# Two top-k selections laid out flat on 128 partitions, with the next bisection threshold prepared while TensorE adds up the counts

## The chip, the cores and the metric

The kernel runs on one core of a Trainium2 chip. The metric is the device time of one execution in microseconds; lower is better. The engines are named as the profile names them: PE is TensorE (PEld its weight loads), DVE is VectorE, ACT is ScalarE, POOL is GpSimd, and SP is SyncE, which here issues DMA transfers.

## The reference

The model works on a graph of 100,000 nodes with 64 features and 25,000 edges. A six-block graph U-Net is followed by three more aggregation layers, each added to its input and layer-normalised. What the change touches is the pooling of the U-Net, which keeps the best half and then the best quarter of the U-Net's nodes by score:

```python
def pool(di, x, src, dst, ew, emask, k):
    w = pool_w[di]
    score = jax.nn.relu(x @ w / jnp.linalg.norm(w))
    topv, perm = jax.lax.top_k(score, k)
    xk = x[perm] * topv[:, None]
    ...
for i in range(1, DEPTH + 1):
    k = int(math.ceil(RATIO * n_cur))
    x, src, dst, ew, emask, perm = pool(i - 1, x, src, dst, ew, emask, k)
    ...
```

`top_k` breaks ties by the lower index, so that the kept set is exact: all nodes above the k-th largest score, and of the nodes that tie with it those that come first.

## The kernel before

The nodes lie in 98 dense chunks of 1,024 nodes (`DCH`, `NODES`). The rows that edges touch lie apart as 25,088 edge slots (`EP`), which are 98 rows of 256 (`EROW`). The U-Net runs block by block; each engine's program walks through the same stages, and a barrier closes each stage. After block 0 and after block 1 a barrier, the function `top_k(0)` or `top_k(1)`, and another barrier follow. No other work is placed between these two barriers.

In `top_k` the scores and helper arrays lie in nine blocks `BLK` of the tile SCR. Each has 98 partitions and 1,536 columns (`NB`): 1,024 dense nodes, 256 edge slots, and 256 more slots that are not counted. SP loads the scores from DRAM and helper arrays (`bulk_keep`: which slots are valid, the node numbers, and for the second selection the first one's keys and choice), 98 rows each.

DVE then finds the k-th largest key by bisection over its bits, in the function `kth`. One iteration of its loop does this, with T1 a tile of four columns (value so far, trial value, bit as an integer, bit as a float):

- L1693 or L1695: trial = value so far plus the bit (float add in the loops over node numbers, integer OR in the loops over score bits),
- L1697: over 1,280 columns (`NC1`) count per partition the keys that reach the trial value, into CNT. The profile shows it as TENSOR_SCALAR_CACHE_REDUCE and a short DVE_READ_ACCUMULATOR,
- L1413 on PE: one matmul with a matrix of ones adds the 98 counts up and gives the sum to all partitions of pH,
- L1700: flag = the bit if the sum reaches k, else 0,
- L1703 or L1705: value so far takes the flag in,
- L1706, L1707: the bit is halved, as an integer and as a float.

The semaphore `bis` counts these six DVE steps, and each waits for the count of the step that it needs; `bis_pe` counts the matmuls. `CALL_BITS` gives 31 and 18 iterations for the first selection (score bits, then node numbers among ties) and 31, 31 and 18 for the second, 129 in all. Around each loop stand whole-block operations of 1,536 columns (L1715 to L1735), and behind the last loop L1738 to L1741 make the mask M_ of kept nodes. L1746 makes F_, mask times score; in the second selection two PE transposes of M_'s edge part (L1420) make `KEPT2`. Only then does DVE signal SP (`to_sp`), which stores F_, M_ and in the first selection two more `bulk_keep` blocks, waits for all of it and enters the barrier.

In the setup of the program SP stores two blocks of `bulk_keep` (L962, L963) ahead of the lookup table.

Of the kernel before, what the change touches and what calls it, by code (L numbers as in the profile page):

```python
# [55 lines left out]
NC1 = NODES + EROW  # L56
STEPS = 2 * (BLOCKS - 2)
assert ECH % UN == 0 and DCH == 2 * ECH and EROW == 2 * P and LAST % 8 == 0


def build(nc, x, src, dst, edge_attr, edge_weight, w1, b1, w2, b2, pool_w, r_w1, r_b1, r_w2, r_b2, out):
    with ExitStack() as ctx:
# [29 lines left out]
        BK = dram("bulk_keep", [4, DCH, NB])  # L92
# [49 lines left out]
        BLK = [SCR[0:DCH, i * NB:(i + 1) * NB] for i in range(9)]  # L142
# [56 lines left out]
        kinds_in = sem("kinds_in")  # L199
# [14 lines left out]
        pool_step, hot_ready, hot_used, bis, bis_pe = (sem(n) for n in ("pool_step", "hot_ready", "hot_used", "bis", "bis_pe"))  # L214
# [626 lines left out]
        SP_PREP = 45  # L841
        TOPK_DMAS = (14, 17)
        BITS = 31
        PLACE_BITS = 18
        CALL_BITS = [BITS, PLACE_BITS, BITS, BITS, PLACE_BITS]
        R_D, R_DP, R_DN, R_S, R_W, R_DF, R_DPF, R_DNF, R_SF, R_TAIL, R_E, R_T1, R_T2, R_DEG = range(14)

# [75 lines left out]
        def _(sp):  # L923
# [38 lines left out]
            sp.dma_start(BK[0], VB).then_inc(sp_in, 16)  # L962
            sp.dma_start(BK[1], NIDB).then_inc(sp_in, 16)  # L963
# [32 lines left out]

            def top_k(n):
                S_, V_, NID_, K2_, SEL_ = BLK[0], BLK[1], BLK[2], BLK[3], BLK[4]
                sp.dma_start(S_[:, 0:NODES], SD[n].rearrange("d g n -> d (g n)")).then_inc(sp_in, 16)
                for g, at in ((1, NODES), (0, NODES + EROW)):  # L1000
                    sp.dma_start(S_[:, at:at + EROW], SE[n, g].rearrange("(r h) -> r h", h=EROW)).then_inc(sp_in, 16)
                sp.dma_start(V_, BK[0]).then_inc(sp_in, 16)
                sp.dma_start(NID_, BK[1]).then_inc(sp_in, 16)
                if n == 1:
                    sp.dma_start(K2_, BK[2]).then_inc(sp_in, 16)
                    sp.dma_start(SEL_, BK[3]).then_inc(sp_in, 16)
                sp.wait_ge(to_sp, 5 + n)
                M_, F_ = BLK[5], BLK[6]

                def put(tile, dense, layers):  # L1010
                    for r in dense:
                        sp.dma_start(DROWS[r * DCH:(r + 1) * DCH].rearrange("d g n -> d (g n)"), tile[:, 0:NODES]).then_inc(sp_in, 16)
                    for r in layers:
                        for g, at in ((1, NODES), (0, NODES + EROW)):
                            sp.dma_start(ROWS[r, g].rearrange("(r h) -> r h", h=EROW), tile[:, at:at + EROW]).then_inc(sp_in, 16)
                if n == 0:
                    put(F_, [1], [2])
                    put(M_, [], [M1_ROW, 10])
                    sp.dma_start(BK[2], S_).then_inc(sp_in, 16)
                    sp.dma_start(BK[3], M_).then_inc(sp_in, 16)  # L1020
                else:
                    put(F_, [0], [4])
                    put(M_, [], [M2_ROW, 6, 8])
                    sp.dma_start(KINDS.rearrange("d g n -> d (g n)"), BLK[8].bitcast(BF16)[:, 0:NODES]).then_inc(sp_in, 16)
                sp.wait_ge(sp_in, 16 * (SP_PREP + 2 + TOPK_DMAS[0] + (TOPK_DMAS[1] if n else 0)))

# [289 lines left out]
        def _(pe):  # L1316
# [84 lines left out]
            def add_up(h):  # L1401

                pe.wait_ge(to_pe, h)
                nc.tensor.matmul(pH[0:DCH, 0:1], ONES[0:DCH, 0:DCH], CNT[0:DCH, :], start=True, stop=True).then_inc(from_pe, 1)

            def top_k(n):
                h = 12 + (0 if n == 0 else 1)
                for s in range(2 if n == 0 else 3):
                    call = s + (0 if n == 0 else 2)
                    before = sum(CALL_BITS[:call])  # L1410
                    with pe.Fori(0, CALL_BITS[call]) as i:
                        pe.wait_ge(bis, i * 6 + (before * 6 + 2))
                        nc.tensor.matmul(pH[0:DCH, 0:1], ONES[0:DCH, 0:DCH], CNT[0:DCH, :], start=True, stop=True).then_inc(bis_pe, 1)  # L1413
                    if s < (1 if n == 0 else 2):
                        add_up(h + s)
                if n == 1:

                    pe.wait_ge(to_pe, h + 2)
                    for half in range(2):
                        ins = nc.tensor.transpose(pY[:, half * DCH:(half + 1) * DCH], BLK[5][:, NODES + half * P:NODES + (half + 1) * P],  # L1420
                                                  IDENT[0:DCH, 0:DCH])
                    ins.then_inc(from_pe, 1)
# [66 lines left out]
        def _(v):  # L1489
# [189 lines left out]
            def kth(call, keys, k, dest):  # L1679

                bits = CALL_BITS[call]
                before = sum(CALL_BITS[:call])
                whole = bits == PLACE_BITS
                link(nc.vector.memset(T1I[0:DCH, 0:1], 0))
                link(nc.vector.memset(T1I[0:DCH, 2:3], 1 << (bits - 1)))
                link(nc.vector.memset(T1[0:DCH, 3:4], float(1 << (bits - 1))))
                with v.Fori(0, bits) as i:
                    g = i * 6 + before * 6  # L1690
                    v.wait_ge(bis, g)
                    if whole:
                        tt(T1[0:DCH, 1:2], T1[0:DCH, 0:1], T1[0:DCH, 3:4], ALU.add).then_inc(bis, 1)  # L1693
                    else:
                        tt(T1I[0:DCH, 1:2], T1I[0:DCH, 0:1], T1I[0:DCH, 2:3], ALU.bitwise_or).then_inc(bis, 1)  # L1695
                    v.wait_ge(bis, g + 1)
                    ts(BLK[6][:, 0:NC1], keys[:, 0:NC1], T1[0:DCH, 1:2], 0.0, ALU.is_ge, ALU.add, accum_out=CNT[0:DCH, :]).then_inc(bis, 1)  # L1697
                    v.wait_ge(bis_pe, i + before + 1)
                    flag = FLAG[:, :].bitcast(F32) if whole else FLAG[:, :]
                    ts(flag[0:DCH, :], pH[0:DCH, 0:1], k, T1[0:DCH, 3:4], ALU.is_ge, ALU.mult).then_inc(bis, 1)  # L1700
                    v.wait_ge(bis, g + 3)
                    if whole:
                        tt(T1[0:DCH, 0:1], T1[0:DCH, 0:1], flag[0:DCH, :], ALU.add).then_inc(bis, 1)  # L1703
                    else:
                        tt(T1I[0:DCH, 0:1], T1I[0:DCH, 0:1], FLAG[0:DCH, :], ALU.bitwise_or).then_inc(bis, 1)  # L1705
                    ts(T1I[0:DCH, 2:3], T1I[0:DCH, 2:3], 1, None, ALU.logical_shift_right).then_inc(bis, 1)  # L1706
                    ts(T1[0:DCH, 3:4], T1[0:DCH, 3:4], 0.5, None, ALU.mult).then_inc(bis, 1)  # L1707
                v.wait_ge(bis, (before + bits) * 6)
                link(copy(dest, T1[0:DCH, 0:1]))

            def top_k(n):
                S_, V_, K3_, K2_, SEL_, M_, F_, CK, TIE = BLK
                kt = lambda i: KTH[0:DCH, i:i + 1]
                v.wait_ge(sp_in, 16 * (SP_PREP + 2 + (5 if n == 0 else TOPK_DMAS[0] + 7)))
                link(ts(S_, S_, NRM[0:DCH, n:n + 1], 0.0, ALU.mult, ALU.max))  # L1715
# [4 lines left out]
                link(ts(K3_, K3_, -1.0, float(1 << 17), ALU.mult, ALU.add))  # L1720
                link(nc.vector.memset(kt(0), float(N // 2 if n == 0 else N // 4)))
                at, call = 0, 0 if n == 0 else 2
# [3 lines left out]
                for s, key in enumerate(keys):  # L1726
                    link(tt(CK, key, gate, ALU.mult))
                    link(stt(out=CK, in0=gate, scalar=1.0, in1=CK, op0=ALU.subtract, op1=ALU.add))
                    kth(call + s, CK, kt(2 * s), kt(2 * s + 1))
                    if s < len(keys) - 1:  # L1730

                        link(ts(F_[:, 0:NC1], CK[:, 0:NC1], kt(2 * s + 1), 0.0, ALU.is_gt, ALU.add, accum_out=CNT[0:DCH, :]))
                        ready(h + s)
                        link(tt(kt(2 * s + 2), kt(2 * s), pH[0:DCH, 0:1], ALU.subtract))
                        link(ts(TIE, CK, kt(2 * s + 1), None, ALU.is_equal))  # L1735
                        gate = TIE
                last = len(keys) - 1
# [94 lines left out]
```

## Time and profile before

| what | value |
|---|---|
| time, median of 3 runs | 8652.56 us (8652.08 to 8657.81) |
| the profiled execution: time, span | 8656.69 us, 8654.8 us |
| PE busy | 6626.7 us, 77% of the span |
| PEld busy | 3263.8 us, 38% |
| DVE busy | 4545.1 us, 53% |
| ACT busy | 3050.2 us, 35% |
| POOL busy | 4474.5 us, 52% |
| granted TensorE clock, mean | 0.882 of full speed |

The span runs from the first to the last instruction of the profiled execution; its time is 1.9 us longer than its span. Busy shares are means over all stages of the program, and the stages have different limits: a share says nothing on one stage.

### The profile page before, as it was taken

What the parts mean: (1) busy time and instruction counts of PE and PEld (TensorE: products, weight loads), DVE (VectorE), ACT (ScalarE), POOL (GpSimd) and SP (SyncE); (2) the same over time, 40 slices, a digit from 0 to 9 for tenths busy, and PEclk for the clock granted to TensorE, in tenths of its full rate; (3) what the DMA queues carried; (4) which work ended last, traced back from release to release, by engine and by line L of the source; (5) the groups of instructions that cost most, each with busy time, mean ns of one, the idle gap of its engine ahead of it and who ended that gap; (6) DMA issues with size and microseconds to landing.
All of it is one profiled execution on the core that took longest, in us unless ns stands there. A gap on an engine that the chain in (4) does not pass through costs nothing.

```text
span 8654.8 us, 123623 instructions
## 1 busy us (share of the span) xinstructions
PE 6626.7 (77%) x23020; PEld 3263.8 (38%) x23020; DVE 4545.1 (53%) x7133; ACT 3050.2 (35%) x6766; POOL 4474.5 (52%) x5110
## 2 busy tenths in 40 slices
PE   5677757743999714999999999998699767767963
PEld 1122223311433212444444444444444443345652
DVE  6623343146543376667667667543666642056652
ACT  0033322311434301444444444433334444345741
POOL 0177738721644202656568768765070567712556
PEclk9899979965999856999999999999799879977985
DMA  0144433205654205445456556543345544344531
GB/s 22 33 135 137 137 103 83 59 22 149 174 154 123 85 0 147 115 120 148 118 120 161 123 126 161 117 94 75 95 107 127 133 126 119 106 131 155 178 115 39
DMA packets 1469397, 968.22 MB, mean 112 GB/s; under 512 B 1042668, under 2 KB 1170262, under 8 KB 1468928
## 3 DMA queue, kind: packets, MB, share of 16 engines
q1 hardware_dynamic: 766360, 554.22, 23.3%
q10 hardware_dynamic: 577370, 277.38, 11.1%
q0 software_dynamic: 125440, 134.09, 8.5%
q8 instruction: 82, 1.34, 0.1%
q14 instruction: 145, 1.19, 0.0%
HBM read 673.85 MB, written 292.73 MB: 112 GB/s over the span
## 4 chain that ended last, share of the span: by engine, by line
PE 48%; issue 17%; POOL 17%; DVE 10%; DMA 2%; SPq 2%; ACT 1%; DVEq 1%; POOLq 1%; ACTq 0%
POOL SCR L398 12%; PE pDH L583 6%; PE pDY L594 6%; PE pY L440 5%; PE pH L431 5%; PE pH L432 4%; PE pGA L413 2%; PE pSC L583 2%; PE pA L348 2%; POOL LKR L398 2%; PE pSE L594 2%; POOL out L1177 1%; DVE SA L328 1%; PE pDH L487 1%; PE pSE L638 1%
## 5 line engine op out<-in xcount | busy, mean ns | idle before, releaser
L398 POOL DMA_INDIRECT SCR<-sums,IST x2744 | 2855.7, 1041 | 1471.1 <-issue 1319.5
L385 POOL COPY IST<-SUMI 128x4 int32 (+1 forms) x784 | 205.8, 263 | 1426.9 <-SPq L230 609.0
L452 ACT ACTIVATE sH<-pH,WED 128x512 f32<-128x512 f32 x588 | 404.2, 687 | 1344.8 <-PE pY L440 1328.6
L602 DVE SCALAR_TENSOR_TENSOR SCR<-pDY,SCR 128x512 f32<-128x512 f32 x560 | 418.1, 747 | 818.7 <-PE pDY L594 816.9
L348 PE MATMUL pA<-IDENT,SA 64*128 64x64 f32 x3528 | 448.2, 256 | 468.5 <-DVE SA L328 270.4
L457 DVE SCALAR_TENSOR_TENSOR X<-pY,WED,X 128x512 f32 (+1 forms) x588 | 439.8, 748 | 673.8 <-PE pY L440 667.9
L413 PE MATMUL pGA<-IDENT,SCR 128*128 128x128 f32 x2940 | 484.2, 291 | 337.6 <-DMA SCR<-sums,IST 251.5
L589 ACT ACTIVATE sDH<-pDH,SCR 128x512 f32<-128x512 f32 x560 | 384.9, 687 | 891.6 <-PE pDH L583 743.7
L583 PE MATMUL pDH<-SCR 128*128 128x512 f32 x1120 | 626.5, 642 | 75.4 <-DVE SCR L602 25.0
L431 PE MATMUL pH<-X,WED 128*128 (+1 forms) x1176 | 634.4, 622 | 30.2 <-ACT sGA L446 29.0
L413 PEld LDWEIGHTS pGA<-IDENT,SCR 128*128 128x128 f32 x2940 | 378.6, 150 | 728.1 <-issue 727.3
L594 PE MATMUL pDY<-sDH,SCR 128*128 128x512 f32 x1120 | 618.1, 634 | 8.3 <-ACT sDH L589 7.9
L432 PE MATMUL pH<-sGA,WED 128*128 128x512 f32 x1176 | 613.9, 604 | 0.0
L440 PE MATMUL pY<-sH,WED 128*128 128x512 f32 x1176 | 603.5, 595 | 6.0 <-DVE X L457 5.3
L348 PEld LDWEIGHTS pA<-IDENT,SA 64*128 64x128 f32 x3528 | 324.1, 156 | 731.9 <-issue 731.9
L328 DVE TENSOR_TENSOR_SCAN SA<-SCR,SA,X 64x512 f32<-64x512 bf16 x343 | 437.4, 1275 | 287.0 <-ACT X L1276 222.9
L506 DVE SCALAR_TENSOR_TENSOR SCR<-pDY,WDD,SCR 128x512 f32<-128x512 f32 x196 | 147.0, 750 | 778.0 <-PE pDY L495 778.0
L328 DVE TENSOR_TENSOR_SCAN SA<-SK,SA,ZT 64x512 f32<-64x512 bf16 x392 | 500.8, 1278 | 74.4 <-DVE ZT L320 70.7
L398 POOL DMA_INDIRECT SCR<-sums_and_attrs,IST x392 | 383.2, 978 | 117.5 <-issue 92.1
L398 POOL DMA_INDIRECT SCR<-in_x,IST x392 | 371.2, 947 | 123.3 <-issue 116.7
L446 ACT ACTIVATE sGA<-pGA 128x512 f32<-128x512 f32 x588 | 347.5, 591 | 239.3 <-PE pGA L413 238.5
L365 ACT ACTIVATE SAT<-pA 128x256 f32<-128x256 f32 x343 | 130.4, 380 | 764.6 <-PE pA L348 764.5
(277 smaller groups left out, 11573.5 us busy)
## 6 DMA issues: line engine op xcount, KB each, us to landing
SCR<-edge_factors SPq DMA_DIRECT2D x980, 128.0 KB
SCR<-dense_and_x_cols SPq DMA_DIRECT2D x394, 256.0 KB, 2.8
dense_and_x_cols<-SCR ACTq DMA_DIRECT2D x392, 256.0 KB, 2.8
sums<-SAT ACTq DMA_DIRECT2D x735, 128.0 KB
SCR<-sums SPq DMA_DIRECT2D x735, 128.0 KB
SCR<-dense_factors SPq DMA_DIRECT2D x396, 128.0 KB
SCR<-sums,IST POOLq DMA_INDIRECT x2744
SK<-keep_row SPq DMA_DIRECT2D x539, 64.0 KB
```

The costliest lines, as they stand in the source:

```text
L328: nc.vector.tensor_tensor_scan(SA[0:C, SLOT[u], :], factors(p, u)[0][0:C, :], data, SA[0:C, SLOT[u - 1], COLS - 1:COLS], ALU.mult, ALU.add ...
L348: ins = nc.tensor.transpose(pA[:, t * C:(t + 1) * C], SA[0:C, SLOT[u], t * P:(t + 1) * P], IDENT[0:C, 0:C])
L398: pool.indirect_dma_start(dest(u, t), None, table, bass.IndirectOffsetOnAxis(IST[:, u, n, t:t + 1], 0)).then_inc(rows_in[u], 16)
L413: ins = nc.tensor.transpose(pGA[:, t * P:(t + 1) * P], GA[:, u, t, :, :].rearrange("p g f -> p (g f)"), IDENT[:, :])
L431: nc.tensor.matmul(pH[:, :], WE[:, 0, :], X[:, cols(kk, u)], start=True, stop=False)
L432: nc.tensor.matmul(pH[:, :], WE[:, 1, :], sGA[:, :], start=False, stop=True).then_inc(eh_ready, 1)
L440: nc.tensor.matmul(pY[:, :], WE[:, 2, :], sH[:, :], start=True, stop=True).then_inc(ey_ready, 1)
L452: nc.scalar.activation(sH[:, :], pH[:, :], ACT.Relu, bias=BE[:, 0:1]).then_inc(eh_relu, 1)
L457: nc.vector.scalar_tensor_tensor(out=X[:, cols(kk, u)], in0=pY[:, :], scalar=BE[:, 1:2], in1=X[:, cols(kk, u)], op0=ALU.add, op1=ALU.add). ...
L583: nc.tensor.matmul(PDH[h][:, :], CW[:, s, 0:P], CX[:, h, :], start=True, stop=True).then_inc(dh_ready[h], 1)
L594: nc.tensor.matmul(PDY[h][:, :], CW[:, s, P:2 * P], SDH[h][:, :], start=True, stop=True).then_inc(dy_ready[h], 1)
L602: nc.vector.scalar_tensor_tensor(out=COUT[:, h, :] if last else CX[:, h, :], in0=PDY[h][:, :], scalar=CW[:, s, 2 * P + 1:2 * P + 2], in1=C ...
```

## The change

The arrays of the top-k stage are taken as flat lists and cut into 128 pieces in place of 98 rows: 784 dense nodes (`DROW`), 196 edge slots and 196 uncounted slots (`FROW`) on each partition, 1,176 columns (`NBP`) in all, of which 980 are counted (`NC1`). The arrays in DRAM keep their bytes, with `bulk_keep` split in three flat parts. So a block takes three transfers where it took one, and more transfers are issued: 9 in place of 5 and 15 in place of 7 for the loads (`TOPK_LOADS`), 13 in place of 10 for the stores of the first selection, and four more in the setup.

In the loop the trial value itself is kept. While PE adds up, DVE forms SHORT, the trial value with its bit taken out and the next lower bit put in (one XOR with SWAP, which holds two neighbouring bits), and shifts SWAP by one. The flag then goes into SHORT, and that is the next trial value. Node numbers get 2^23 added, so that the integer operations serve them too. PE waits on a semaphore of its own, `counted`.

Behind the last loop SP is signalled twice: once when M_ is there, and once when F_ is. In the second selection the edge part of M_ comes back from DRAM as 98 rows (`KROWS`) for the transposes, behind a wait of SP for the six edge stores.

```diff
-NC1 = NODES + EROW
+DROW = DCH * NODES // P
+FROW = EP // P
+NBP = DROW + 2 * FROW
+NC1 = DROW + FROW
...
-        BLK = [SCR[0:DCH, i * NB:(i + 1) * NB] for i in range(9)]
+        BLK = [SCR[:, i * NBP:(i + 1) * NBP] for i in range(9)]
+        KROWS = SCR[0:DCH, 9 * NBP:9 * NBP + EROW]
...
-        SP_PREP = 45
-        TOPK_DMAS = (14, 17)
+        SP_PREP = 49
+        TOPK_LOADS = (9, 15)
+        TOPK_DMAS = (22, 25)
...
-            sp.dma_start(BK[0], VB).then_inc(sp_in, 16)
-            sp.dma_start(BK[1], NIDB).then_inc(sp_in, 16)
+            for n, tile in enumerate((VB, NIDB)):
+                for part, (at, width) in zip(bulk_parts(n), ((0, NODES), (NODES, EROW), (NODES + EROW, EROW))):
+                    sp.dma_start(part.rearrange("(r h) -> r h", h=width), tile[:, at:at + width]).then_inc(sp_in, 16)
...
+            def bulk_load(tile, n):
+                for part, (at, width) in zip(bulk_parts(n), PARTS):
+                    sp.dma_start(tile[:, at:at + width], flat(part)).then_inc(sp_in, 16)
...
                 if n == 0:
+                    put(M_, [], [M1_ROW, 10])
+                    bulk_save(S_, 2)
+                    bulk_save(M_, 3)
+                    sp.wait_ge(to_sp, 6)
                     put(F_, [1], [2])
-                    put(M_, [], [M1_ROW, 10])
-                    sp.dma_start(BK[2], S_).then_inc(sp_in, 16)
-                    sp.dma_start(BK[3], M_).then_inc(sp_in, 16)
                 else:
+                    put(M_, [], [M2_ROW, 6, 8])
+                    sp.wait_ge(sp_in, 16 * (before + 6))
+                    sp.dma_start(KROWS, ROWS[M2_ROW, 1].rearrange("(r h) -> r h", h=EROW)).then_inc(kept_in, 16)
+                    sp.wait_ge(to_sp, 8)
                     put(F_, [0], [4])
-                    put(M_, [], [M2_ROW, 6, 8])
...
-                        pe.wait_ge(bis, i * 6 + (before * 6 + 2))
-                        nc.tensor.matmul(pH[0:DCH, 0:1], ONES[0:DCH, 0:DCH], CNT[0:DCH, :], start=True, stop=True).then_inc(bis_pe, 1)
+                        pe.wait_ge(counted, i + (before + 1))
+                        nc.tensor.matmul(pH[:, 0:1], ONES[:, :], CNT[:, :], start=True, stop=True).then_inc(bis_pe, 1)
...
-                    g = i * 6 + before * 6
+                    g = i * 5 + before * 5
                     v.wait_ge(bis, g)
-                    if whole:
-                        tt(T1[0:DCH, 1:2], T1[0:DCH, 0:1], T1[0:DCH, 3:4], ALU.add).then_inc(bis, 1)
-                    else:
-                        tt(T1I[0:DCH, 1:2], T1I[0:DCH, 0:1], T1I[0:DCH, 2:3], ALU.bitwise_or).then_inc(bis, 1)
-                    v.wait_ge(bis, g + 1)
-                    ts(BLK[6][:, 0:NC1], keys[:, 0:NC1], T1[0:DCH, 1:2], 0.0, ALU.is_ge, ALU.add, accum_out=CNT[0:DCH, :]).then_inc(bis, 1)
+                    ts(BLK[6][:, 0:NC1], keys[:, 0:NC1], TRIAL, 0.0, ALU.is_ge, ALU.add, accum_out=CNT[:, :]).then_inc(counted, 1)
+                    tt(SHORTI, TRIALI, SWAPI, ALU.bitwise_xor).then_inc(bis, 1)
+                    ts(SWAPI, SWAPI, 1, None, ALU.logical_shift_right).then_inc(bis, 1)
                     v.wait_ge(bis_pe, i + before + 1)
...
+                    ts(FLAG[:, :], pH[:, 0:1], k, BIT, ALU.is_ge, ALU.mult).then_inc(bis, 1)
                     v.wait_ge(bis, g + 3)
...
+                    tt(TRIALI, SHORTI, FLAG[:, :], ALU.bitwise_or).then_inc(bis, 1)
+                    ts(BIT, BIT, 0.5, None, ALU.mult).then_inc(bis, 1)
...
+                v.sem_inc(to_sp, 1)
+                link(tt(F_, M_, S_, ALU.mult))
                 if n == 1:
+                    link(tt(BLK[8].bitcast(BF16)[:, 0:DROW], M_[:, 0:DROW], SEL_[:, 0:DROW], ALU.add))
+                v.sem_inc(to_sp, 1)
+                if n == 1:
+                    v.wait_ge(kept_in, 16)
                     ready(h + 2)
                     link(copy(KEPT2[:, :].rearrange("p (r h) -> p h r", h=2), pY[:, 0:2 * DCH].rearrange("p (h r) -> p h r", h=2)))
```

The first place is DVE's loop over the 31 score bits in the first selection. T is the tile T1, and the brackets name the semaphore that the row waits for. This stands there before:

```order
L1695 TENSOR_TENSOR T<-T 98x1 [waits bis]
L1696 REGISTER_ALU
L1697 TENSOR_SCALAR SCR,CNT<-SCR,T 98x1280 [waits bis]
L1698 REGISTER_ALU
L1700 TENSOR_SCALAR FLAG<-pH,KTH,T 98x1 [waits bis_pe]
L1701 REGISTER_ALU
L1705 TENSOR_TENSOR T<-T,FLAG 98x1 [waits bis]
L1706 TENSOR_SCALAR T<-T 98x1
L1707 TENSOR_SCALAR T<-T 98x1
L1689 REGISTER_ALU
L1689 COMPARE_AND_BRANCH
```

The same loop of the changed kernel, on DVE again:

```order
L1724 TENSOR_SCALAR SCR,CNT<-SCR,T 128x980 [waits bis]
L1725 TENSOR_TENSOR T<-T 128x1
L1726 TENSOR_SCALAR T<-T 128x1
L1727 REGISTER_ALU
L1728 TENSOR_SCALAR FLAG<-pH,KTH,T 128x1 [waits bis_pe]
L1729 REGISTER_ALU
L1730 TENSOR_TENSOR T<-T,FLAG 128x1 [waits bis]
L1731 TENSOR_SCALAR T<-T 128x1
L1721 REGISTER_ALU
L1721 COMPARE_AND_BRANCH
```

The count now opens the iteration. Two one-column operations stand between it and the wait for PE, where none stood; two stand behind the flag, where three stood.

The second place is SP behind the second selection's last loop, where the results are stored. Before:

```order
L1012 DMA dense_factors<-SCR 98x1024 [waits to_sp]
L1015 DMA edge_factors<-SCR 98x256 x8
L1024 DMA dense_kinds<-SCR 98x1024
L794 UNCONDITIONAL_BRANCH [waits sp_in,phase_ends]
L794 ISA
```

The same place on SP in the changed kernel:

```order
L1038 DMA edge_factors<-SCR 128x196 [waits to_sp]
L1038 DMA edge_factors<-SCR 128x196 x5
L1051 DMA SCR<-edge_factors 98x256 [waits sp_in]
L1038 DMA edge_factors<-SCR 128x196 [waits to_sp]
L1038 DMA edge_factors<-SCR 128x196
L1040 DMA dense_factors<-SCR 128x784
L1054 DMA dense_kinds<-SCR 128x784
L799 UNCONDITIONAL_BRANCH [waits sp_in,phase_ends]
L799 ISA
```

Six edge stores moved to the front, a load that waits for them came in behind them, and the stores of F_ moved behind that load.

## Rows read from the trace of the kernel before

**Rows 1.** Busy us by stretch: PE, PEld, DVE, ACT, POOL, PEclk, DMA share, GB/s.

```profile
1835.00:1925.00 90.00, 14.67 (x60) 12.12 (x60) 67.73 (x211) 0.00 (x0) 0.00 (x0) 0.50 0.00 0
3006.00:3260.00 254.00, 39.65 (x162) 32.77 (x162) 191.76 (x574) 0.00 (x0) 0.00 (x0) 0.50 0.00 0
3420.00:3450.00 30.00, 30.00 (x88) 13.86 (x88) 16.77 (x22) 13.00 (x26) 23.89 (x28) 1.00 0.43 102
4000.00:5000.00 1000.00, 935.29 (x2927) 427.34 (x2926) 653.95 (x804) 441.99 (x1111) 691.08 (x746) 0.97 0.55 132
```

**Rows 2.** Timeline, one iteration: start, duration, instruction, idle before and its releaser.

```profile
1839.51 0.16 DVE L1695 TENSOR_TENSOR T<-T 98x1 int32<-98x1 int32 x1
1839.70 1.55 DVE L1697 TENSOR_SCALAR_CACHE_REDUCE SCR<-SCR,T 98x1280 f32<-98x1280 f32 x1
...
1841.31 0.49 PE L1413 MATMUL pH<-CNT,ONES 98*98 98x1 f32 x2 [2.52 <-DVE SCR L1697]
1841.84 0.28 DVE L1700 TENSOR_SCALAR FLAG<-pH,KTH,T 98x1 int32<-98x1 f32 x1 [0.58 <-PE pH L1413]
1842.15 0.16 DVE L1705 TENSOR_TENSOR T<-T,FLAG 98x1 int32<-98x1 int32 x1
1842.23 0.15 DVE L1706 TENSOR_SCALAR T<-T 98x1 int32<-98x1 int32 x1
1842.29 0.14 DVE L1707 TENSOR_SCALAR T<-T 98x1 f32<-98x1 f32 x1
1842.52 0.16 DVE L1695 TENSOR_TENSOR T<-T 98x1 int32<-98x1 int32 x1
```

**Rows 3.** Timeline: L1707 in the first and the 31st iteration of a loop.

```profile
1836.24 0.14 DVE L1707 TENSOR_SCALAR T<-T 98x1 f32<-98x1 f32 x1
...
1926.66 0.14 DVE L1707 TENSOR_SCALAR T<-T 98x1 f32<-98x1 f32 x1
```

**Rows 4.** Groups by line and shape on DVE: busy us, mean ns of one.

```profile
L1697 DVE TENSOR_SCALAR_CACHE_REDUCE SCR<-SCR,T 98x1280 f32<-98x1280 f32 x129 | 199.4, 1546 | 4.6
...
L1727 DVE TENSOR_TENSOR SCR<-SCR 98x1536 f32<-98x1536 f32 x5 | 8.8, 1758 | 0.2
...
L1720 DVE TENSOR_SCALAR SCR<-SCR 98x1536 f32<-98x1536 f32 x2 | 1.9, 960 | 0.1
...
L1745 DVE TENSOR_TENSOR SCR<-SCR 98x1024 bf16<-98x1024 f32 x1 | 1.2, 1224 | 0.0
...
L1604 DVE TENSOR_SCALAR X<-X 98x1024 f32<-98x1024 f32 x1 | 0.7, 694 | 0.0
```

**Rows 5.** Timeline, setup: a matmul with all 128 rows and columns of ones.

```profile
52.06 0.56 PE L1324 MATMUL pSC<-SMALL,ONES 128*128 128x4 f32 x2 [52.06 <-DVEq L1520]
52.66 0.16 DVE L1522 COPY SMALL<-pSC 128x2 f32<-128x2 f32 x1 [0.80 <-PE pSC L1324]
```

**Rows 6.** DMA queue of SP, packets, MB: first load of the selection.

```profile
q1 hardware_dynamic: 560, 1.81, 42.4%
```

**Rows 7.** The same of the second selection's load.

```profile
q1 hardware_dynamic: 784, 3.01, 57.8%
```

**Rows 8.** One us of that load; columns as in Rows 1.

```profile
2984.00:2985.00 1.00, 0.00 (x0) 0.00 (x0) 0.00 (x0) 0.00 (x0) 0.00 (x0) 0.50 0.81 246
```

**Rows 9.** DMA queue of SP as in Rows 6: stores behind the first selection.

```profile
q1 hardware_dynamic: 1008, 2.21, 57.8%
```

**Rows 10.** Timeline behind the first selection, to the next stage's first instruction.

```profile
1994.00 1.76 DVE L1746 TENSOR_TENSOR SCR<-SCR 98x1536 f32<-98x1536 f32 x1
...
2006.87 0.18 POOL L385 COPY IST<-SUMI 128x4 int32<-128x4 int32 x1 [203.58 <-SPq L230]
```

**Rows 11.** The same behind the second selection.

```profile
3271.02 0.59 PE L1420 MATMUL pY<-IDENT,SCR 98*128 98x98 f32 x2 [9.40 <-DVEq L1676]
...
3275.51 3.89 SPq L1015 DMA_DIRECT2D edge_factors<-SCR  x8
...
3282.83 0.50 SPq L294 DMA_DIRECT2D SCR<-keep_row  x1
```

More of the change, by code:

```diff
@@ L91, in build @@
         KINDS = dram("dense_kinds", [DCH, 2, COLS], BF16)
-        BK = dram("bulk_keep", [4, DCH, NB])
+        BK = dram("bulk_keep", [4, DCH * NB])
         X = sb("X", [P, EP])
@@ L995, in stages, with flat, bulk_save @@
                 return [(0, rows)] + ([(2, lambda kk, u, c: sums_sp(sp, sums_behind(b, m), kk, u))] if fused else [])
+            def flat(a):
+                return a.rearrange("(r h) -> r h", r=P)
+            def bulk_load(tile, n):
+                for part, (at, width) in zip(bulk_parts(n), PARTS):
+                    sp.dma_start(tile[:, at:at + width], flat(part)).then_inc(sp_in, 16)
+            def bulk_save(tile, n):
+                for part, (at, width) in zip(bulk_parts(n), PARTS):
+                    sp.dma_start(flat(part), tile[:, at:at + width]).then_inc(sp_in, 16)
@@ L1004, in top_k @@
+                for g, (at, width) in ((1, PARTS[1]), (0, PARTS[2])):
+                    sp.dma_start(S_[:, at:at + width], flat(SE[n, g])).then_inc(sp_in, 16)
+                bulk_load(V_, 0)
+                bulk_load(NID_, 1)
                 if n == 1:
-                    sp.dma_start(K2_, BK[2]).then_inc(sp_in, 16)
-                    sp.dma_start(SEL_, BK[3]).then_inc(sp_in, 16)
-                sp.wait_ge(to_sp, 5 + n)
+                    bulk_load(K2_, 2)
+                    bulk_load(SEL_, 3)
@@ L1403, in add_up @@
                 pe.wait_ge(to_pe, h)
-                nc.tensor.matmul(pH[0:DCH, 0:1], ONES[0:DCH, 0:DCH], CNT[0:DCH, :], start=True, stop=True).then_inc(from_pe, 1)
+                nc.tensor.matmul(pH[:, 0:1], ONES[:, :], CNT[:, :], start=True, stop=True).then_inc(from_pe, 1)
             def top_k(n):
@@ L1677, in ready, with kth @@
                 v.wait_ge(from_pe, h - 2)
-            def kth(call, keys, k, dest):
+            def kth(call, keys, k, dest, base):
                 bits = CALL_BITS[call]
                 before = sum(CALL_BITS[:call])
[L1685 to L1688, printed above, removed]
+                TRIAL, SHORT, SWAP, BIT = (T1[:, i:i + 1] for i in range(4))
+                TRIALI, SHORTI, SWAPI = (T1I[:, i:i + 1] for i in range(3))
+                link(nc.vector.memset(TRIALI, base | 1 << (bits - 1)))
+                link(nc.vector.memset(SWAPI, 3 << (bits - 2)))
+                link(nc.vector.memset(BIT, float(1 << (bits - 1))))
@@ L1701, in kth @@
                     v.wait_ge(bis, g + 3)
[L1702 to L1707, printed above, removed]
```

60 lines of the change are left out of this document (29 added, 31 removed).

## The prediction

> **What bounds the kernel now.** I read the busy time by stretch first, since the program runs stage behind stage and a mean share over all of it says nothing on one. In the loops of the two selections DVE is busy 68 of 90 us and 192 of 254 us, PE 15 and 40; ACT, POOL and the DMA engines do nothing [rows 1]. So nothing else is there for the selections to hide behind: what leaves their chain of work leaves the program, microsecond for microsecond.
>
> The timeline then gives that chain [rows 2]. One iteration goes, from start to start: trial value to count 0.19 us, count to matmul 1.61, matmul to flag 0.53, flag to the value's update 0.31, two halvings 0.07 each, and 0.23 from the last halving over the loop's branch to the next trial value. That adds up to 3.01, and 30 iterations of one loop took 1926.66 - 1836.24 = 90.42 us, 3.014 each [rows 3]. The reader is to see two things there: DVE stands idle for 0.58 us while PE adds up, and the one-column operations cost their 0.07 to 0.19 us each at either end of the count, where nothing covers them. The code asks for 129 iterations, some 389 us of 8,655.
>
> **The change part by part, the loop.** (1) The count covers 980 columns in place of 1,280. The changed operation takes 1546 ns [rows 4]; the trace has no second width of it. Operations with two tensor inputs go from 1758 ns at 1,536 columns to 1224 at 1,024, 1.04 ns a column; those with one go from 960 to 694, 0.52 a column [rows 4]. At 1.04, 1,280 columns are 1,331 ns with 215 left as a fixed part, much like the 160 that L1727 leaves; at 0.52 the fixed part would be 880, which no other row has. So I take 300 x 1.04 = 0.313 us. The ends are 300 x 0.52 = 0.156 and, if all of it shrinks with the width, 1546 x 300/1280 = 0.362.
>
> (2) The trial value no longer precedes the count: 0.19 us [rows 2]. Its stand-in (SHORT) and the shift run behind the count, where DVE idled 0.58 us. They need about 0.07 from start to start and 0.15 for the last, some 0.25 us with a start-up; 0.3 us of the gap is left, so they cost nothing. With that cover gone they would cost 0.14 to 0.25 an iteration.
>
> (3) One halving fewer stands behind the update: 0.07 [rows 2]. The ends are nothing, if the loop's branch sets that time, and 0.14, if one instruction fewer shortens the branch's part as well.
>
> (4) The matmul takes 128 rows and columns of ones where it took 98. The nearest row is a 128x128 matmul with four columns in the setup: 0.60 us from its start to DVE's next instruction, against 0.53 [rows 2, 5]. I take +0.06 for one column. The ends are nothing and 0.49 x 30/98 = 0.15. PE waits for the count as it did before, by another semaphore; nothing else is queued behind that wait.
>
> Per iteration: -0.313 - 0.19 - 0.07 + 0.06 = -0.513, so a period of 2.50 us, and 129 x 0.513 = 66.2 us less.
>
> **Around the loops.** Whole-block operations go from 1,536 to 1,176 columns: 360 x 1.04 = 0.375 us for one with two tensors, 0.187 for one with one [rows 4]. Ahead of M_ the first selection has six and four of them, the second twelve and five, and three more counts save 0.313 each: 18 x 0.375 + 9 x 0.187 + 0.94 = 9.4 us. Three matmuls outside the loops cost +0.2.
>
> The loads: the first selection loads 1.81 MB in 560 packets by five transfers, the second 3.01 MB in 784 by seven [rows 6, 7]. Both come to 112 packets a transfer, 98 rows and 14 more. I read the 14 as one closing packet for each DMA engine in use: 14 engines of 16 with seven rows each. The share of 0.81 at 246 GB/s [rows 8] is near 14/16 = 0.875. Since 128 rows divide into 16 times eight, I take the rate 16/14 higher: the bytes take 7.4 and 12.2 us at 246 GB/s, and an eighth of both is 2.4 us less. The ends are nothing and twice that. More issues do not bind: at 0.49 us each (eight stores in 3.89 [rows 11]) 15 issues are 7.4 us, within 10.7. The Trainium skill, "DMA: Bandwidth & Descriptors", section "Why a DMA increments its semaphore by 16 and not by 1", states that a transfer uses the largest number of engines up to 16 that divides its slowest dimension; by that 98 rows give 14 and 128 give 16, and the packet counts here agree.
>
> The first selection's stores: M_ is there when L1746 starts at 1994.00, and the next stage begins at 2006.87, 12.9 us later [rows 10]. L1746 took 1.76 of it and the transfers 11.1, of which 2.21 MB at 246 GB/s are 9.0 and 2.1 are ends [rows 8 to 10]. Now L1746's work lies beside the stores of M_. I add 7.9 us for the bytes, 2.1 for the ends, 0.1 for the signal and 0.4 because four small stores lead: 10.5, so 2.4 less (ends 1 and 4).
>
> The second's: from M_ (just ahead of the transposes at 3271.02) to the next stage at 3282.83 are 11.9 us [rows 11]. Now six edge stores take 2.9 us to issue, SP waits for them (about 2.0 us, an estimate: the last store issued before, at about 3279.85, had landed and the barrier was past 3.0 us later), and five more issues follow, 2.4. With 3.0 to the next stage that is 10.3, so 1.6 less. Queued behind SP's new wait are the load of KROWS and the stores of F_; DVE waits for the first. That leg is 4.9 + 0.5 + 2.0 for the load and 1.1 for the transposes and their copy, 8.5, and ends ahead of the stores. The ends are 0.4 more and 2.6 less.
>
> The setup issues four transfers more, 1.9 us if bare, but 2 MB are moving there at the same time: +0.3, between 0 and 1.9.
>
> **The sum.** -66.2 - 9.4 + 0.2 - 2.4 - 2.4 - 1.6 + 0.3 = -81.5 us. The profiled execution took 8656.7 us (its span and 1.9 around it), so it would take 8575.2; it lies 4.1 above the median of the runs, and the median goes from 8652.6 to 8571. All unfavourable ends together save some 33 us, all favourable ones some 110.
>
> **The rivals.** *The count pays only 0.52 ns a column, with a large fixed part.* Then 300 columns are worth 0.156 us, and the time is 8571 + 129 x 0.157 + 0.5 = 8592. Against it: 880 ns of fixed part, while every other row leaves 160 to 215. The Trainium skill, "VectorE: DVE Perf Modes", section "The perf-mode tier table (the rule you actually need)", gives one-input scalar operations on fp32 in SBUF twice the base rate. L1720 and L1604 bear that out; the 1546 ns of L1697, a one-input operation that also accumulates, do not. 5%.
>
> *The loop's head takes the gain back.* The trial update is now followed by one instruction and the branch, and the count itself waits for that one's completion. If the time between update and count stays at the 0.56 us that it had [rows 2], 0.37 to the old head and 0.19 behind it, then terms (2) and (3) are lost: 129 x 0.26 = 33.5, 8605. For it: one semaphore wait stands there as before. Against it: the 0.19 is the old trial operation's own duration of 0.16 and a hand-over. 10%.
>
> *More is gained*: matmul cost nothing, the count shrinks with its width, the tail saves 0.14, loads twice the gain: 8571 - 7.7 - 6.3 - 9 - 2.4 = 8546. 8%.
>
> *Slower: TensorE's clock in the stages behind.* They run later against whatever sets the clock. Between 4000 and 5000 PE is busy 935 of 1,000 us at a granted 0.97 [rows 1]. If that stretch alone fell to x, it would lengthen by 1000 x (0.97/x - 1), which passes 81.5 at x = 0.897; at 0.85 it costs 141, and the time is 8712. For it: the selections themselves run at 0.50 (1.2 GHz) [rows 1], so a pause does lower the clock. Against it: soon behind the longer pause, from 3420 on, PE is at 1.00, and the pauses only get shorter. 3%.
>
> **How the numbers follow.** The forecast case has 72%, its own range is 8558 to 8584 (the tail or the matmul off by 0.1 us an iteration). With the rivals' 5, 10, 8 and 3 that is 98; 2 are left for no change. The range from 8550 to 8593 takes in the first rival and most of the case that gains more, and leaves out the second and the slow one. A change within 0.2% (17 us) is about what a measurement of this kernel cannot tell from none. Faster by more: 0.72 + 0.05 + 0.10 + 0.08, 0.95. Same 0.02, slower 0.03.
>
> **What would show it.** In the changed trace: a count of about 1.23 us on 980 columns (1.39 by the first rival); 2.50 us from count to count; both new one-column operations ended ahead of the flag, with DVE still idle for some 0.3 us; about 0.59 from matmul to flag; 144 packets a transfer; the next stage 10.5 and 10.3 us behind M_. A period above 2.6 us, a KROWS load that lands later than the last store, or a granted clock below 0.9 between 4000 and 5000 would make the prediction wrong.

## The result, and the profile after

The changed kernel took 8589.87 us in the median of four runs (8581.52 to 8592.76), the kernel before 8655.18 beside it (8652.08 to 8658.56): a ratio of 0.9924, 95% interval 0.9908 to 0.9940. That is faster, inside the range of 8550 to 8593 but at its upper end, and above the 8558 to 8584 that stood for the forecast case alone. The profiled execution took 8590.93 us with a span of 8589.0, 65.8 less than the span before; 81.5 were forecast. Spans are compared below.

One iteration, to be set beside [rows 2] (timeline: start, duration, instruction, idle before it and its releaser):

```profile
1839.44 1.23 DVE L1724 TENSOR_SCALAR_CACHE_REDUCE SCR<-SCR,T 128x980 f32<-128x980 f32 x1 [0.16 <-DVE T L1731]
...
1840.60 0.15 DVE L1725 TENSOR_TENSOR T<-T 128x1 int32<-128x1 int32 x1
1840.67 0.15 DVE L1726 TENSOR_SCALAR T<-T 128x1 int32<-128x1 int32 x1
...
1840.73 0.59 PE L1443 MATMUL pH<-CNT,ONES 128*128 128x1 f32 x2 [2.03 <-DVE SCR L1724]
1841.36 0.28 DVE L1728 TENSOR_SCALAR FLAG<-pH,KTH,T 128x1 int32<-128x1 f32 x1 [0.55 <-PE pH L1443]
1841.67 0.16 DVE L1730 TENSOR_TENSOR T<-T,FLAG 128x1 int32<-128x1 int32 x1
1841.75 0.14 DVE L1731 TENSOR_SCALAR T<-T 128x1 f32<-128x1 f32 x1
1842.06 1.23 DVE L1724 TENSOR_SCALAR_CACHE_REDUCE SCR<-SCR,T 128x980 f32<-128x980 f32 x1 [0.16 <-DVE T L1731]
```

From start to start: count to matmul 1.29 us, matmul to flag 0.63 (0.53 before), flag to update 0.31, update to the next count 0.39. The two new operations end at 1840.82, well ahead of the flag, with DVE idle for 0.55 us behind them (some 0.3 was forecast: they start 0.07 us before the count's row ends, and the matmul's wait grew by 0.10). The period is 2.62 us in the first loop and 2.63 in the next three; the last is treated below.

The busy time by stretch and the groups by shape (columns as in [rows 1, 4]):

```profile
1835.00:1925.00 90.00, 19.36 (x66) 16.55 (x66) 64.99 (x235) 0.00 (x0) 0.00 (x0) 0.50 0.00 0
...
4000.00:5000.00 1000.00, 935.99 (x2937) 426.47 (x2938) 648.30 (x793) 443.79 (x1122) 699.98 (x765) 0.97 0.54 131
```

```profile
L1724 DVE TENSOR_SCALAR_CACHE_REDUCE SCR<-SCR,T 128x980 f32<-128x980 f32 x129 | 159.1, 1234 | 24.3 <-DVE T L1731 23.1 <-DVE T L1720 1.2
...
L1751 DVE TENSOR_TENSOR SCR<-SCR 128x1176 f32<-128x1176 f32 x5 | 6.9, 1384 | 0.2
...
L1744 DVE TENSOR_SCALAR SCR<-SCR 128x1176 f32<-128x1176 f32 x2 | 1.5, 773 | 0.1
```

The selection is still DVE's and PE's alone, and the granted clock from 4000 to 5000 is 0.97 as before. The count takes 1234 ns.

SP's queue during the second load (packets, MB), and one us of it:

```profile
q1 hardware_dynamic: 2160, 3.01, 76.7%
```

```profile
2960.00:2961.00 1.00, 0.00 (x0) 0.00 (x0) 0.00 (x0) 0.00 (x0) 0.00 (x0) 0.50 1.01 375
```

That is 2160 / 15 = 144 packets a transfer and 375 GB/s, against 246 [rows 8]. Over the middle of the load it is 340 to 392 (2959 to 2964), against 246 to 283 before (2984 to 2991). Behind the last loops (timeline):

```profile
1971.74 1.44 DVE L1765 SCALAR_TENSOR_TENSOR SCR<-SCR,KTH 128x1176 f32<-128x1176 f32 x1
...
1982.02 0.19 POOL L390 COPY IST<-SUMI 128x4 int32<-128x4 int32 x1 [174.99 <-SPq L235]
...
3204.18 1.44 DVE L1765 SCALAR_TENSOR_TENSOR SCR<-SCR,KTH 128x1176 f32<-128x1176 f32 x1
...
3210.22 0.37 SPq L1051 DMA_DIRECT2D SCR<-edge_factors  x1
...
3212.00 0.45 SPq L1054 DMA_DIRECT2D dense_kinds<-SCR  x1
...
3212.87 0.36 DVE L1774 COPY KEPT<-pY 128x196 f32<-128x196 f32 x1 [4.72 <-PE pY L1450]
...
3215.09 0.51 SPq L299 DMA_DIRECT2D SCR<-keep_row  x1
```

M_ is there when L1765 ends, at 1973.18 and 3205.62; the next stage comes 8.8 and 9.5 us later (10.5 and 10.3 forecast). The KROWS leg ends at 3213.23, ahead of the stores, which release the next stage.

Term by term, from the two profiles (us; a loop is its iterations times its period):

| term | forecast | measured |
|---|---|---|
| five loops, 129 iterations | -66.2 | -48.9 (390.1 to 341.2) |
| other DVE work and three matmuls | -9.2 | -9.8 |
| both loads, first issue to first DVE operation | -2.4 | -5.3 (9.81 to 8.08, 14.65 to 11.04) |
| first and second stores | -2.4, -1.6 | -4.1, -2.5 |
| setup | +0.3 | +0.8 |
| stages that the change doesn't touch | 0 | +4.0 |

The last row is no effect of the change that a run could show: over the profiles of this study the stretch from the setup to the first load alone takes 1413 to 1422 us, in kernels old and new.

### The profile page after: what moved, and what is told of

It reads as the page before. It is cut to its first block, busy times and chain, and to the rows that moved or that the text cites. A ratio compares the mean times of both kernels' runs of the same rounds, so it can differ in the third digit from the quotient of the medians.

```text
span 8589.0 us, 123517 instructions
## 1 busy us (share of the span) xinstructions
PE 6643.9 (77%) x23020; PEld 3277.3 (38%) x23020; DVE 4494.5 (52%) x7133; ACT 3050.0 (36%) x6766; POOL 4490.6 (52%) x5110
## 4 chain that ended last, share of the span: by engine, by line
PE 51%; issue 16%; POOL 14%; DVE 10%; DMA 2%; SPq 2%; ACT 2%; DVEq 1%; POOLq 1%; ACTq 1%
POOL SCR L403 11%; PE pDH L588 6%; PE pDY L599 6%; PE pY L445 5%; PE pH L436 5%; PE pH L437 4%; PE pGA L418 3%; PE pSC L588 2%; PE pA L353 2%; PE pSE L599 2%; PE pDY L500 2%; PE pSE L500 1%; PE pDH L492 1%; PE pSE L643 1%; DVE SA L333 1%
```

## The experiments

Ratios are to the kernel before, in runs on the same chip.

**Layout and order apart.** One kernel keeps the flat layout and takes the old order of the steps, in integers:

```diff
+                    tt(TRIALI, VALUEI, BITI, ALU.bitwise_or).then_inc(bis, 1)
+                    v.wait_ge(bis, g + 1)
+                    ts(BLK[6][:, 0:NC1], keys[:, 0:NC1], TRIAL, 0.0, ALU.is_ge, ALU.add, accum_out=CNT[:, :]).then_inc(bis, 1)
-                    ts(BLK[6][:, 0:NC1], keys[:, 0:NC1], TRIAL, 0.0, ALU.is_ge, ALU.add, accum_out=CNT[:, :]).then_inc(counted, 1)
-                    tt(SHORTI, TRIALI, SWAPI, ALU.bitwise_xor).then_inc(bis, 1)
-                    ts(SWAPI, SWAPI, 1, None, ALU.logical_shift_right).then_inc(bis, 1)
...
-                    tt(TRIALI, SHORTI, FLAG[:, :], ALU.bitwise_or).then_inc(bis, 1)
+                    tt(VALUEI, VALUEI, FLAG[:, :], ALU.bitwise_or).then_inc(bis, 1)
+                    ts(BITI, BITI, 1, None, ALU.logical_shift_right).then_inc(bis, 1)
```

> The flat layout on 128 partitions alone: the loop's six steps stand in the order of the kernel before (trial value ahead of the count, both halvings behind the update), in integers throughout. Theory 1: 3.014 less 0.313 for 300 columns plus 0.10 for the longer matmul, a period of 2.80; the time is about 23 us above the changed kernel's, 42 below the kernel before. The forecast's own sizes (matmul +0.06, tail shortened by 0.07) would put the period at 2.76 and the distance to the changed kernel at 34 us.

Measured: 8602.18 us, ratio 0.9948 (0.9931 to 0.9964), period 2.80 to 2.81. The other takes the new order on the old 98 partitions and 1,280 columns (`T1[0:DCH, ...]`, `BLK` and the transfers as before):

> The new order of the loop alone, on the old 98 partitions and 1,280 columns, with the old transfers. Theory 1: 0.19 us less for the trial value, 0.02 more at the loop's end, matmul as before (0.53): a period of 2.84, some 22 us below the kernel before. The forecast's sizes (0.19 and 0.07 less): a period of 2.75, some 34 us below. Matmul start to flag tells the price of 30 rows and columns of ones: 0.53 here against 0.63 in the changed kernel if the width is what costs.

Measured: 8628.41 us, ratio 0.9978 (0.9969 to 0.9988), period 2.83 to 2.85 in the first four loops, matmul to flag 0.53. In the second loop the layout alone is worth 3.027 - 2.814 = 0.213 us, the order alone 3.027 - 2.847 = 0.180, and both together 0.393: they add up. The layout was forecast at 0.253 (the matmul's +0.10 for +0.06 is the gap) and the order at 0.26.

**The loop's end.** The halving moves into PE's gap, so that no operation stands behind the update (the bit starts at twice its value):

```diff
                     ts(SWAPI, SWAPI, 1, None, ALU.logical_shift_right).then_inc(bis, 1)
+                    ts(BIT, BIT, 0.5, None, ALU.mult).then_inc(bis, 1)
+                    v.wait_ge(bis, g + 3)
...
-                    v.wait_ge(bis, g + 3)
+                    v.wait_ge(bis, g + 4)
...
-                    ts(BIT, BIT, 0.5, None, ALU.mult).then_inc(bis, 1)
```

> The halving of the bit moves from behind the update into the gap in which PE adds up (it starts at twice the value); the loop and its branch stay. In the changed kernel the next count starts 0.39 us after the update's start. Theory 1, the loop's end on DVE's sequencer (register step, branch, first wait) sets that time whatever stands between: still 0.36 to 0.39 us, a period of 2.60 to 2.62, time within 3 us of the changed kernel's. Theory 2, the count waits for the halving to complete: 0.19 to 0.23 us, a period of 2.44, about 23 us less than the changed kernel.

Measured: 8579.49 us, ratio 0.9922 (0.9905 to 0.9939), period 2.62 to 2.63. The timeline:

```profile
1851.85 0.59 PE L1443 MATMUL pH<-CNT,ONES 128*128 128x1 f32 x2 [2.03 <-DVE SCR L1724]
1852.47 0.28 DVE L1730 TENSOR_SCALAR FLAG<-pH,KTH,T 128x1 int32<-128x1 f32 x1 [0.49 <-PE pH L1443]
1852.79 0.16 DVE L1732 TENSOR_TENSOR T<-T,FLAG 128x1 int32<-128x1 int32 x1
1853.17 1.23 DVE L1724 TENSOR_SCALAR_CACHE_REDUCE SCR<-SCR,T 128x980 f32<-128x980 f32 x1 [0.22 <-DVE T L1732]
```

Update to count stays at 0.38 us with nothing between. With one operation it was 0.39, with two (the kernel before, and the old order on the flat layout) 0.37. The releaser that the changed kernel's row names, L1731, is thus not what ends the count's wait. Then the loops written out on DVE and PE, with no branch:

```diff
-                with v.Fori(0, bits) as i:
+                for i in range(bits):
```

> The five bisection loops are written out, 129 iterations without a branch, on DVE and on PE; order of operations and waits as in the changed kernel, so the count still waits for the halving. Theory 1 (the loop's end sets the time): update to count falls from 0.39 to about 0.26 us (0.08 to the halving, 0.15 for it, 0.03 to hand over), a period of 2.49, some 16 us less than the changed kernel. Theory 2 (the halving's completion sets it): 0.39 us and a period of 2.62 as before, no gain.

Measured: 8565.35 us, ratio 0.9904 (0.9888 to 0.9921), period 2.49, update to count 0.26:

```profile
1850.08 0.16 DVE L1731 TENSOR_TENSOR T<-T,FLAG 128x1 int32<-128x1 int32 x1
1850.15 0.15 DVE L1732 TENSOR_SCALAR T<-T 128x1 f32<-128x1 f32 x1
1850.34 1.23 DVE L1725 TENSOR_SCALAR_CACHE_REDUCE SCR<-SCR,T 128x980 f32<-128x980 f32 x1
```

So DVE's branch and register steps cost 0.13 us an iteration, and under them one or two halvings are free. With no halving behind the update the same comparison gives more: 0.38 us with the loop, 0.20 without it (below), so 0.18. Count to matmul stays at 1.29 us, so PE's own branch is not on the path. The Trainium skill, "Advanced Engine Details and Errata", section "Control Flow Timing", puts a compare-and-branch at about 108 ns; the 0.13 to 0.18 here also hold register steps and do not contradict that.

**The halving out of the way.** With the loops written out, the halving can leave the tail as well. First in PE's gap, as above:

> Loops written out and the halving in PE's gap, both at once. By theory 1 (the loop's end sat on the path, now nothing is left but the waits for completions) the update is the last operation: 0.16 us and 0.03 to hand over, so update to count 0.19 us against 0.26 in the written-out kernel and 0.39 with the loop; a period of 2.42 and some 27 us less than the changed kernel (2.621 to 2.634 in the loops). If the early halving gains as little here as it did with the loop, 2.49.

Measured: 8561.05 us, ratio 0.9901 (0.9886 to 0.9916), period 2.50 (2.53 in the first loop, where two iterations took some 2.9). Update to count fell to 0.20 as expected, but matmul to flag rose to 0.70:

```profile
1851.80 0.59 PE L1443 MATMUL pH<-CNT,ONES 128*128 128x1 f32 x2 [1.91 <-DVE SCR L1725]
1852.50 0.28 DVE L1731 TENSOR_SCALAR FLAG<-pH,KTH,T 128x1 int32<-128x1 f32 x1 [0.56 <-PE pH L1443]
```

The expectation missed that. Ahead of the flag the code waits for two semaphores here, `bis_pe` and `bis`. In the program as built, the wait for `bis_pe` has become an instruction of its own, and the flag's operation behind it carries only the wait for `bis`, which was met long before; the flag follows PE's end by 0.11 us. In the loop with the same early halving it is the other way round: the wait for `bis` sits on a register step, the flag's operation itself waits for `bis_pe`, and it follows PE's end by 0.03 us. The second place is between flag and update, with one wait at each:

```diff
                     ts(FLAG[:, :], pH[:, 0:1], k, BIT, ALU.is_ge, ALU.mult).then_inc(bis, 1)
+                    ts(BIT, BIT, 0.5, None, ALU.mult).then_inc(bis, 1)
                     v.wait_ge(bis, g + 3)
```

> The changed kernel with its loops written out and the halving of the step between the wait for the flag and the update's use of it, so that the flag's operation carries one wait. Theory 1 (a second wait on the operation that takes the flag cost 0.07 us in the kernel with the early halving): matmul's start to flag 0.63 us, update to next count 0.20 us, period 2.43 us, some 25 us below the changed kernel. Rival (the 0.07 us is due to the update and the count standing closer, whatever the waits): 0.70 us and a period of 2.50 us, as in the kernel with the early halving.

Measured: 8566.25 us, ratio 0.9895 (0.9880 to 0.9910), period 2.43:

```profile
1852.03 0.58 PE L1443 MATMUL pH<-CNT,ONES 128*128 128x1 f32 x2 [1.84 <-DVE SCR L1725]
1852.65 0.28 DVE L1729 TENSOR_SCALAR FLAG<-pH,KTH,T 128x1 int32<-128x1 f32 x1 [0.54 <-PE pH L1443]
1852.85 0.14 DVE L1730 TENSOR_SCALAR T<-T 128x1 f32<-128x1 f32 x1
1852.96 0.16 DVE L1732 TENSOR_TENSOR T<-T,FLAG 128x1 int32<-128x1 int32 x1
1853.16 1.23 DVE L1725 TENSOR_SCALAR_CACHE_REDUCE SCR<-SCR,T 128x980 f32<-128x980 f32 x1
```

Matmul to flag is 0.62, update to count 0.20, and the halving adds nothing to the 0.31 from flag to update. Theory 1's size holds and its rival falls, but the number of waits alone is not the cause, since the loop with the early halving has both and lost nothing. What sets the slow case apart is PE's wait in an instruction of its own; that this costs the 0.07 us is argued, as the two waits in the other order were not tried. The loops take 313.4 us in place of 341.2; the whole time can't be told from the 8561.05.

**The matmul in one pass.** The counts of a partition are whole numbers up to 980 (the expectation below speaks of the 784 dense ones alone) and exact in fp16:

```diff
-        CNT = sb("CNT", [P, 1])
+        CNT = sb("CNT", [P, 1], F16)
+        ONEH = sb("ONEH", [P, P], F16)
...
-                nc.tensor.matmul(pH[:, 0:1], ONES[:, :], CNT[:, :], start=True, stop=True).then_inc(bis_pe, 1)
+                nc.tensor.matmul(pH[:, 0:1], ONEH[:, :], CNT[:, :], start=True, stop=True).then_inc(bis_pe, 1)
```

> As the kernel with written-out loops and early halving, with the counts and the ones in 16-bit floats (counts up to 980 are exact in them). Two fp32 passes of the matmul become one: the second pass starts 0.24 us after the first in the trace, so matmul start to flag falls from 0.63 to about 0.39 us and the period from 2.42 to 2.18, 31 us less than the kernel it is made from. That is the price of the second pass. If the hand-overs and not the passes made up the 0.63, it stays above 0.55.

Measured, on the early halving: 8510.82 us, ratio 0.9841 (0.9827 to 0.9854), period 2.11, matmul to flag 0.30 where it was 0.70. That is 0.40 us, and 0.24 were expected: the one pass left takes 0.18 us, less than half of the two passes' 0.59. On the halving behind the flag:

> The same with counts and ones in fp16 (the counts of one partition are at most 784 and exact in it), so that the matmul is one pass. Theory 1: matmul's start to flag 0.23 us (0.30 with two waits), period 2.03 us, 129 times 0.07 or some 9 us below the one-pass kernel with the early halving, about 8,502 us. Rival: 0.30 us and 2.11 us as there, about 8,511 us.

Measured: 8510.86 us, ratio 0.9830 (0.9817 to 0.9844), period 2.03:

```profile
1851.98 0.18 PE L1444 MATMUL pH<-CNT,ONEH 128*128 128x1 f16 x1 [1.85 <-DVE SCR L1727]
1852.20 0.28 DVE L1731 TENSOR_SCALAR FLAG<-pH,KTH,T 128x1 int32<-128x1 f32 x1
```

Its loops take 262.3 us against 271.8; the whole times of the two can't be told from each other. By its loops this is the fastest version; the changed kernel's own ratio is 0.9924.

**The fifth loop.** In the changed kernel the last loop's period is 2.74 us, 0.10 above the others, and the kernel with the new order on the old layout shows the same (2.96 against 2.85). Four memsets of an unused column ahead of that loop move its instructions:

```diff
                 for s, key in enumerate(keys):
+                    for _ in range(4 if s == 2 else 0):
+                        link(nc.vector.memset(kt(7), 0.0))
```

> The changed kernel with four one-column memsets ahead of its fifth loop only, which move that loop's instructions in memory. Theory: the 2.736 us that the fifth loop takes against 2.633 of loops two to four come from where its instructions lie. Then the fifth loop comes down to 2.63 us. If they come from its data (node numbers, raised by 2^23), it stays at 2.74; the second loop, of the same kind, takes 2.634.

Measured: 8572.15 us (one run). The first and the last count of the fifth loop, 17 periods apart, in the changed kernel:

```profile
3149.68 1.23 DVE L1724 TENSOR_SCALAR_CACHE_REDUCE SCR<-SCR,T 128x980 f32<-128x980 f32 x1 [0.23 <-DVE T L1720]
...
3196.19 1.23 DVE L1724 TENSOR_SCALAR_CACHE_REDUCE SCR<-SCR,T 128x980 f32<-128x980 f32 x1 [0.28 <-DVE T L1731]
```

and with the memsets:

```profile
3142.80 1.23 DVE L1724 TENSOR_SCALAR_CACHE_REDUCE SCR<-SCR,T 128x980 f32<-128x980 f32 x1 [0.23 <-DVE T L1720]
...
3187.56 1.23 DVE L1724 TENSOR_SCALAR_CACHE_REDUCE SCR<-SCR,T 128x980 f32<-128x980 f32 x1 [0.17 <-DVE T L1731]
```

46.51 / 17 = 2.736 against 44.76 / 17 = 2.633: the 0.10 us was idle time ahead of the count. It is not the data's, which are the same in both. The memsets move the loop's instructions and start it some 0.5 us later; that the place is what counts is argued from that, as a late start can hardly act on 17 periods. The whole time of one run can't show the 1.9 us.

**The loads.** Three kernels ask why they got faster. First the kernel before with its rows split, so that 96 of them can use 16 engines:

```diff
+                def load(dst, a):
+                    for part in (slice(0, 96), slice(96, DCH)):
+                        sp.dma_start(dst[part], a[part]).then_inc(sp_in, 16)
```

> The kernel before, with each load of the two selections cut into rows 0 to 95 and rows 96 and 97; bytes, row lengths and places as before, loops as before. If the number of DMA engines in use (14 for 98 rows, 16 for 96) is the whole difference in rate, the loads fall from 9.81 and 14.65 us to about 8.1 and 11.0, as in the changed kernel. If it is worth 16/14 alone and the rest comes from the layout, to 8.9 and 13.1. If the engine count does nothing, they stay.

Measured: 8642.42 us (one run), loads of 10.09 and 14.54 us. One us of the second load:

```profile
2985.00:2986.00 1.00, 0.00 (x0) 0.00 (x0) 0.00 (x0) 0.00 (x0) 0.00 (x0) 0.50 1.06 258
```

The share is that of 16 busy engines, as are the packets, 812 = 7 x (96 + 16) + 7 x (2 + 2); and no more bytes move: 234 to 289 GB/s from 2981 to 2988, against 246 to 283 before. Next the kernel before with the row pieces as short as the changed kernel's, `slice(0, 784), slice(784, NB)` of the columns:

> The kernel before, with every load of a block cut along the columns into pieces of 3,136 and 3,008 bytes a row, as the changed kernel's loads have them; the rows stay 98, the stages that follow the load stay the same. Theory A, the length of the pieces makes the changed kernel's loads faster: from the issue of the first load to the first VectorE operation about 8.1 us (9.81 before, 8.08 changed), second load 11.0 us (14.65 before, 11.04 changed), and some 330 GB/s or more at the middle of the load. Theory B, the layout over 128 partitions does: 9.8 us and 14.6 us as before, near 250 GB/s. The whole time can't tell the theories apart (5 us in 8,650).

Measured: 8649.82 us (one run), loads of 9.15 and 14.26 us:

```profile
2985.00:2986.00 1.00, 0.00 (x0) 0.00 (x0) 0.00 (x0) 0.00 (x0) 0.00 (x0) 0.50 0.91 246
```

Theory B but for 0.7 us of the first load. Last the changed kernel with the dense parts loaded in two halves:

```diff
+            def halves(tile, a):
+                for rows in (slice(0, 64), slice(64, P)):
+                    sp.dma_start(tile[rows, 0:DROW], a[rows, :]).then_inc(sp_in, 16)
```

> The changed kernel, with the dense part of every block loaded by two transfers, partitions 0 to 63 and then 64 to 127, in place of one; 12 and 20 load transfers. Theory P (a transfer's rate depends on which partitions it reaches, as the Trainium skill, SBUF - State Buffer, section on the DMA port swizzle, has it: partitions 0 to 63 share eight of sixteen ports): the dense bytes, 1.2 and 2.0 MB, run at half of the changed kernel's 375 GB/s while each half is under way, which adds up to 3.2 and 5.3 us: loads of up to 11.3 and 16.3 us, less if two halves of different transfers overlap. Theory R (only the number of engines and the rows' length count, 64 rows are 4 for each of 16 engines): 8.1 to 8.5 and 11.0 to 12.2 us, the changed kernel's with three and five more issues of 0.47 us. The whole time can't tell them apart.

Measured: 8593.69 us (one run), loads of 10.48 and 14.18 us:

```profile
2963.00:2964.00 1.00, 0.00 (x0) 0.00 (x0) 0.00 (x0) 0.00 (x0) 0.00 (x0) 0.50 1.00 227
...
2965.00:2966.00 1.00, 0.00 (x0) 0.00 (x0) 0.00 (x0) 0.00 (x0) 0.00 (x0) 0.50 1.01 227
```

The loads are 2.4 and 3.1 us longer than the changed kernel's, but that alone decides nothing: the issues stood 0.56 us apart, where theory R had 0.47, and the last of them ended 2.6 and 4.2 us later than in the changed kernel. The rate behind the last issue, where no issue holds a transfer back, does decide. This run's last issue of the second load ended at 2964.82, and the engines then moved 227 GB/s while busy; the changed kernel's ended at 2961.29, and this is its us from 2962 on:

```profile
2962.00:2963.00 1.00, 0.00 (x0) 0.00 (x0) 0.00 (x0) 0.00 (x0) 0.00 (x0) 0.50 1.00 340
```

So theory R, by which the rate stays, falls; theory P has the direction right. Neither the number of engines nor the length of the pieces sets the rate. That the partitions which one transfer reaches set it fits all three runs; but a half transfer also gives each engine four rows in place of eight, and no run separates the two.

## Why the prediction was right, and where it was wrong

Right: the chain in the loops of both selections set most of the gain, 48.9 of 65.8 us; nothing came to stand in their place, and the clock behind stayed. (1) The count's 0.313 us for 300 columns came as 1546 - 1234 = 312 ns, so the first rival's 1.39 us fell; that the median lies 2 us below that rival's 8592 is chance. (2) The trial operation left the path, and its stand-ins are hidden: on the old layout, matmul to flag stayed at 0.53. The whole-block operations (1,176 columns take 1384 and 773 ns) are right within 0.6 us.

Wrong in four places:

- (3), one halving fewer behind the update, forecast at -0.07 us, measured +0.02 (0.37 to 0.39 from update to the next operation). The end that the text gave with its condition, nothing "if the loop's branch sets that time", came nearest; 129 x 0.09 = 11.6 us. The second rival, in which the head takes the gain back, happened by a third: 0.56 us became 0.39, not 0.30.
- (4), the matmul, forecast at +0.06 from a row with four columns, measured +0.10: 129 x 0.04 = 5.2 us. It was inside its ends.
- The fifth loop's 0.10 us by the place of its instructions, 18 x 0.10 = 1.9 us, was no term at all.
- The loads and stores, 5.5 us better than forecast in sum. The packets came as told, 144 a transfer, so the reading of 14 and 16 engines stands, and with it the rule of the Trainium skill cited there. But that the rate goes with the number of engines fell: 96 rows on 16 engines moved no faster. The first stores moved 298 to 383 GB/s from 1976 to 1981, where their bytes were priced at 246; no run asks why. The Trainium skill, "SBUF — State Buffer", section "Door 1: The DMA port swizzle (why `[64,N]` ≈ `[32,N]`)", has the rate go with the ports that a transfer's partitions reach, partitions 0 to 63 reaching half of them. The run with 64 and 64 rows agrees in direction. By the ports listed there 98 rows reach all of them too, but unevenly. If the fullest port sets the time, which no run tests, it takes eight rows of 6,144 B with 98 rows and eight of 4,704 B with 128: an estimate of 246 x 6144 / 4704 = 321 GB/s, and the trace shows 375 in the quoted microsecond.

The first three come to 18.7 us; the loops missed by 17.3 (the steps are read to 0.01 us, and 129 of those are 1.3). The loads and stores gave back 5.5 more than forecast, the untouched stages took 4.0. By its own sign, a period above 2.6 us, the forecast of the loop was wrong; the total stayed in the range since that range reached to the first rival, whose mechanism did not occur. That is luck.

## What to carry to other kernels

In a short loop on one engine, look for what the branch hides before counting an operation at the tail as a gain: taking one out, or both, changed nothing until the loop was written out. Then price the sequential hand-overs one by one, as the one-pass matmul (0.4 us an iteration) was worth more here than either half of the change. A DMA share of 1.0 says that engines have packets, not that bytes move at full rate; compare GB/s. Here transfers over all 128 partitions were the fastest, and two halves of 64 did not replace one.

## What the runs showed of the hardware that was not expected

- With PE's wait in an instruction of its own ahead of the operation that takes PE's result, that operation started 0.11 us behind PE's end; with the wait on the operation itself, 0.03 to 0.04.
- A loop of the same operations on the same data took 2.736 us an iteration, and 2.633 with four memsets ahead of it. The place of its instructions is the likely cause; which property of the place does it stays open.
- A 128x128 by one-column matmul takes 0.59 us in fp32 (two passes) and 0.18 in fp16, at the 1.2 GHz (0.50) of this stage.
- DMA engines counted as busy (shares of 1.00 and 1.01) moved 227 GB/s where the dense parts came in transfers over 64 partitions, and 375 where all transfers reached 128.
